# A language-model layer on eight cores: P summed by VectorE, a new order of loads and engines in the head, and the low scales made by GpSimd

**Trace summary.** One profiled execution on the slowest core, in us unless ns is written; L12 is line 12 of the kernel. 1 busy time (PEld: TensorE's weight loads), 2 busy tenths in 40 slices (PEclk: granted clock), 3 DMA queues, 4 the chain that ended last, 5 costly groups with the idle time before them and its releaser, 6 DMA issues.

```text
span 183.6 us, 3181 instructions; the slowest of 8 cores (182.1 to 184.4 us)
## 1 busy us (share of the span) xinstructions
PE 174.0 (95%) x1348; PEld 138.2 (75%) x1348; DVE 134.8 (73%) x185; ACT 86.2 (47%) x105; POOL 7.9 (4%) x18
## 2 busy tenths in 40 slices
PE   7998889998988899999999999999999999999994
PEld 2776668874467897878878787787878878787762
DVE  3447479999797999999999889598787953613113
ACT  3126797434034963756727725553561574111200
POOL 0510002000000100100001001000100000000000
PEclk9999999999999999999999999999999999999999
DMA  5868999991001353623803700800520000000003
GB/s 109 260 187 257 320 336 320 245 224 41 0 4 57 86 118 78 138 44 86 175 0 108 152 0 0 175 0 2 123 52 0 0 4 0 0 4 0 0 0 114
DMA packets 4831, 17.53 MB, mean 95 GB/s; under 512 B 693, under 2 KB 972, under 8 KB 4690
## 3 DMA queue, kind: packets, MB, share of 16 engines
q1 hardware_dynamic: 3456, 11.01, 20.1%
q0 software_dynamic: 1216, 6.33, 16.0%
q10 hardware_dynamic: 146, 0.00, 0.0%
HBM read 10.62 MB, written 0.52 MB: 61 GB/s over the span
## 4 chain that ended last, share of the span: by engine, by line
PE 72%; DVE 11%; DMA 7%; issue 4%; ACT 2%; SPq 2%; POOL 1%; POOLq 0%; DVEq 0%
PE ps L544 43%; PE ps L569 23%; DMA packed_sb<-packed 7%; PE ps L523 4%; PE ps L457 1%; POOL early L268 1%; DVE parts_sb L744 1%; ACT w L299 1%; SPq L227 1%; DVE codes L700 1%; DVE region L807 1%; DVE region L824 1%; DVE x2T L879 1%; DVE region L819 1%; DVE region L829 1%
## 5 line engine op out<-in xcount | busy, mean ns | idle before, releaser
L544 PE MATMUL ps<-x2T,w 128*128 128x256 f16 (+1 forms) x480 | 43.8, 251 | 1.6 <-ACT x2T L364 1.4
L544 PE MATMUL ps<-x2T,early 128*128 128x256 f16 x384 | 43.2, 273 | 0.0
L544 PEld LDWEIGHTS ps<-x2T,w 128*128 128x128 f16 x480 | 38.9, 98 | 5.6 <-ACT x2T L364 1.8
L544 PEld LDWEIGHTS ps<-x2T,early 128*128 128x128 f16 x384 | 37.6, 98 | 4.3
L886 DVE SCALAR_TENSOR_TENSOR region<-region,undo,ps 128x512 f32<-128x512 f32 x16 | 11.9, 745 | 23.2 <-PE ps L544 23.2
L382 ACT ACTIVATE region<-region 128x512 f16<-128x512 f32 x16 | 10.1, 631 | 34.6 <-DVE region L886 34.6
L299 ACT ACTIVATE w<-codes 128x2048 f16<-128x2048 fp8e4 x12 | 22.8, 1900 | 4.1 <-DVE codes L700 4.1
L299 ACT ACTIVATE early<-codes 128x2048 f16<-128x2048 fp8e4 x12 | 22.7, 1896 | 0.0
L569 PE MATMUL ps<-w,region 128*128 128x256 f16 (+1 forms) x144 | 22.1, 308 | 0.0
L569 PE MATMUL ps<-early,region 128*128 128x256 f16 (+1 forms) x144 | 21.8, 308 | 0.0
L480 PE MATMUL ps<-early 128*128 128x256 f32 x80 | 18.9, 382 | 2.3 <-DMA early<-w_in 2.3
(11 more groups left out here) (117 smaller groups left out, 128.4 us busy)
## 6 DMA issues: line engine op xcount, KB each, us to landing
scl<-parts_sb POOLq DMA_DIRECT2D x8, 768.0 KB, 5.5
early<-w_in SPq DMA_DIRECT2D x10, 512.0 KB, 11.5
packed_sb<-packed SPq DMA_DIRECT2D x8, 384.0 KB, 5.0
w_out_sb<-w_out SPq DMA_DIRECT2D x1, 1024.0 KB, 11.9
region<-all_scales SPq DMA_DIRECT2D x1, 768.0 KB, 7.3
early<-p_rows SPq DMA_DIRECT2D x1, 256.0 KB, 3.0
out<-h SPq DMA_DIRECT2D x1, 256.0 KB, 2.1
out<-h SPq DMA_DIRECT2D x2, 128.0 KB, 1.9
```

Source lines behind the costliest of these rows:

```text
L544: last = nc.tensor.matmul(ps[:, GATE_BANK + 2 * b + m, i * TOK + first:i * TOK + first + count], w[:, ws, m, 1 - kt // 2, at:at + P], x2T[ ...
```

**Old kernel.**

- median of the runs: 185.77 us
- profiled execution, its own time: 186.93 us
- its cores' spans: 182.1 to 184.4 us
- granted TensorE clock, all cores: 1.0
- busy, share of the span: PE / DVE / ACT / POOL: 95% / 73% / 47% / 4%
- PE, 55 to 60, 60 to 65, 65 to 70 us: 4.47, 4.20, 5.00 us of 5
- DVE, 35 to 40, 40 to 45, 65 to 70, 70 to 80 us: 4.72, 4.83, 4.88 of 5, 9.98 of 10
- transfers, 20 to 35 us: 312, 333, 327 GB/s in stretches of 5 us

**Task.**

```python
h = einsum('bse,me->bsm', E[token_ids], P)               # 16 x 128 x 512
proj = layernorm(h) @ w_in.T                             # q, k, v, a, g
q = q * rsqrt(mean(q * q, over a head of 32) + RMS_EPS)
k = tanh(k); a = clip(sigmoid(a + 2), 0.6, 0.9995); u = k * v
# chunks of 64:
prefix = cumprod(a); states = prefix * (state + cumsum(u / max(prefix, 1e-6)))
gate = sigmoid(g)
h = h + (gate * (q * memory) + (1 - gate) * v) @ w_out.T
# W = LUT[4-bit code] * scales[row, block of 32]
gate = x @ Wg.T; up = x @ Wu.T                           # x = layernorm(h), 512 -> 4096
h = h + (gelu_tanh(gate) * up) @ Wd.T
```

**Change tried.**

- SyncE's order of loads was p, w_in 0, packed 0, w_in 1, (gathers issued), w_in 2, scales, w_in 3, 4, w_out, packed 1, w_in 5 to 9. It is p, w_in 0, 1, packed 0, w_in 2, 3, (gathers issued), scales, w_in 4, 5, 6, packed 1, w_in 7, 8, 9, w_out.
- The mean of P was four accumulating matmuls; VectorE now sums the four parts and one matmul follows. TensorE's fold(0) comes ahead of the Gram matrix, and folds 1 to 4 come earlier.
- The low part of the scales was three operations of VectorE (multiply and subtract). GpSimd now multiplies three times and subtracts once. The wait for parts_ready moves from value(0) to second_norm(0).
- scales_sb moves out of the buffer that holds vs, into one shared with h, xn2 and x2T.
- VectorE, ScalarE and TensorE have new orders up to the first feed-forward step, among them both projections of tile 0 together, project(1,1) behind turn_x2(0), and ScalarE's converts of group 1 behind x2_high(1).

```diff
@@ -97,9 +97,13 @@
-        h = sb("h", [P, TT, D], F32)
-        x2T = sb("x2T", [P, 2, KT, TOK], F16)
-        xn2 = sb("xn2", [P, TT, D], F32)
+        late = sb("late", [P, 3 * TT * D], F32)
+        h = late[:, 0:TT * D].rearrange("p (t d) -> p t d", t=TT)
+        xn2 = late[:, TT * D:2 * TT * D].rearrange("p (t d) -> p t d", t=TT)
+        x2T = late[:, 2 * TT * D:3 * TT * D].bitcast(F16).rearrange("p (x k s) -> p x k s", x=2, k=KT)
+        scales_sb = late[:, 0:MATS * GW].rearrange("p (m w) -> p m w", m=MATS)
+        grown = late[:, MATS * GW:2 * MATS * GW].rearrange("p (m w) -> p m w", m=MATS)
@@ -138,8 +142,6 @@
-        scales_sb = region[:, UNITS * W:UNITS * W + MATS * GW].rearrange("p (m w) -> p m w", m=MATS)
         emb_t = sb("emb_t", [P, TOK], F32)
@@ -233,17 +236,20 @@
             load_w_in(0)
+            load_w_in(1)
             load_packed(0)
-            load_w_in(1)
+            load_w_in(2)
+            load_w_in(3)
             sp.wait_ge(gathers_issued, 1)
-            load_w_in(2)
             sp.dma_start(flat(scales_sb), all_scales).then_inc(scales_in, 16)
-            load_w_in(3)
             load_w_in(4)
+            load_w_in(5)
+            load_w_in(6)
+            load_packed(1)
+            load_w_in(7)
+            load_w_in(8)
+            load_w_in(9)
             sp.dma_start(flat(w_out_sb), w_out).then_inc(w_out_in, 16)
-            load_packed(1)
-            for j in range(5, N_PIECES):
-                load_w_in(j)
             for g in range(2, GROUPS):
@@ -279,6 +285,13 @@
                                            bass.bass_isa.ReduceOp.max).then_inc(gmax_ready, 1)
+            pool.wait_ge(s_up_ready, 1)
+            for m in range(MATS):
+                nc.gpsimd.tensor_scalar(grown[:, m, :], scales_sb[:, m, :], s_w[:, m:m + 1], None, ALU.mult)\
+                    .then_inc(scales_grown, 1)
+            pool.wait_ge(scales_grown, MATS)
+            pool.wait_ge(high_ready, 1)
+            nc.gpsimd.tensor_tensor(parts_sb[:, 1], grown, parts_sb[:, 0], ALU.subtract).then_inc(parts_ready, 1)
             pool.wait_ge(parts_ready, 1)
@@ -343,11 +356,7 @@
             def value(u):
-                src = piece(u, V)
-                if u == 0:
-                    act.wait_ge(parts_ready, 1)
-                nc.scalar.activation(vs[:, u, :], src, ACT.Copy).then_inc(v_copied, 1)
+                nc.scalar.activation(vs[:, u, :], piece(u, V), ACT.Copy).then_inc(v_copied, 1)
@@ -381,68 +390,84 @@
                     act.wait_ge(step_used, s - INTER_SLOTS + 1)
                 nc.scalar.activation(inter[:, s % INTER_SLOTS, 0, :], th[:, s % 2, :], ACT.Copy).then_inc(inter_hi, 1)
...
+            def scale_scales():
+                act.wait_ge(s_up_ready, 1)
+                act.wait_ge(scales_in, 16)
+                for m in range(MATS):
+                    nc.scalar.activation(parts_sb[:, 0, m, :], scales_sb[:, m, :], ACT.Copy, scale=s_up[:, m:m + 1])\
+                        .then_inc(scales_scaled, 1)
...
             act.dma_start(ids_sb[:, :], ids).then_inc(ids_in, 16)
             act.dma_start(last_row[:, :], table[VOCAB - 1:VOCAB, :]).then_inc(last_in, 16)
             act.wait_ge(ones_ready, 1)
             nc.scalar.activation(warm[:, 0:1], bias[:, 0:1], ACT.Sqrt)
...
+            copy_last_row()
+            copy_gram()
+            copy_wc(0)
+            copy_pt()
+            copy_wc(1)
             copy_emb(0)
-            copy_wc(0)
             copy_emb(1)
             root_first(0)
             root_first(1)
-            copy_wc(1)
+            copy_wc(2)
+            convert(0, 0)
             copy_embs(0)
             copy_embs(1)
-            convert(0, 0)
-            copy_wc(2)
+            copy_wc(3)
+            copy_wc(4)
+            convert(0, 1)
             square_q(0)
-            convert(0, 1)
+            square_q(1)
             root_q(0)
-            square_q(1)
-            copy_wc(3)
-            act.wait_ge(s_up_ready, 1)
-            act.wait_ge(scales_in, 16)
-            for m in range(MATS):
-                nc.scalar.activation(parts_sb[:, 0, m, :], scales_sb[:, m, :], ACT.Copy, scale=s_up[:, m:m + 1])\
-                    .then_inc(scales_scaled, 1)
             root_q(1)
-            copy_wc(4)
             nc.scalar.activation(warm[:, 1:2], bias[:, 0:1], ACT.Sigmoid)
             decay(0)
             copy_wc(5)
+            scale_scales()
             decay(1)
-            convert(0, 2)
             copy_wc(6)
+            value(0)
             key(0)
-            value(0)
             copy_wc(7)
             key(1)
             value(1)
             copy_wc(8)
             copy_wc(9)
-            nc.scalar.activation(sg[:, 0, :], piece(0, G), ACT.Sigmoid).then_inc(g_sig, 1)
-            for t in range(TT):
-                last_gate(t)
+            first_gate()
+            last_gate(0)
+            last_gate(1)
             nc.scalar.activation(warm[:, 2:3], bias[:, 0:1], ACT.Sqrt)
             root_second(0)
             x2_high(0)
+            convert(0, 2)
+            root_second(1)
+            nc.scalar.activation(warm[:, 3:4], bias[:, 0:1], ACT.Gelu_apprx_tanh)
+            x2_high(1)
+            convert(1, 0)
+            convert(1, 1)
             copy_h(0)
-            root_second(1)
-            convert(1, 0)
-            x2_high(1)
             copy_h(1)
-            nc.scalar.activation(warm[:, 3:4], bias[:, 0:1], ACT.Gelu_apprx_tanh)
             for s in range(STEPS):
                 g = s // 2 + 1
                 ffn_gelu(s)
-                if s % 2 == 0 and g < GROUPS:
+                if s % 2 == 0 and 0 < s and g < GROUPS:
                     convert(g, 1)
                 ffn_high(s)
                 if s % 2 == 0 and g < GROUPS:
@@ -456,6 +481,30 @@
...
+            def make_mean():
+                pe.wait_ge(p_summed, 1)
+                nc.tensor.matmul(ps[:, MEAN_BANK, 0:P], mean[:, :], p_sum[:, :], start=True, stop=True)\
+                    .then_inc(mean_made, 1)
...
             def turn_emb(t):
@@ -488,8 +539,15 @@
+            def free_bank(i):
+                u, section = PIECES[i - PIECE_BANKS]
+                used = {Q: q_normed, A: a_sig, K: k_tanh, V: v_copied, G: g_sig}[section]
+                pe.wait_ge(used, u + 1)
             def make_piece(i):
                 pe.wait_ge(wc_copied, i + 1)
+                if i >= PIECE_BANKS:
+                    free_bank(i)
                 for c in range(UC):
@@ -514,15 +576,22 @@
+                pe.wait_ge(pt_copied, 1)
                 pe.wait_ge(q_used, t + 1)
...
             def project(u, t):
+                if u == 0:
+                    pe.wait_ge(w_out_in, 16)
+                    pe.wait_ge(y_ready, 1)
+                else:
+                    pe.wait_ge(y_ready, 2 + t)
                 for c in range(UC):
...
                                             w_out_sb[:, cc, :], start=False, stop=(cc == CT - 1))
-                return last
+                if u == UNITS - 1:
+                    last.then_inc(attn_made, 1)
@@ -546,6 +615,14 @@
                 return last
+            def open_gates(m):
+                if m == 0:
+                    pe.wait_ge(x2_hi, 1)
+                    pe.wait_ge(v_copied, UNITS)
+                pe.wait_ge(w_ready, m + 1)
+                for s in range(FIRST_STEPS):
+                    gate_up(s, 0, SEQ_LEN, m)
@@ -580,83 +657,50 @@
             pe.wait_ge(ones_ready, 1)
             nc.tensor.matmul(ps[:, IOTA_BANK, 0:P], iota[0:1, :], ones[0:1, :], start=True, stop=True)\
                 .then_inc(iota_turned, 1)
-            keep_warm(1)
...
             keep_warm(WARM_SECOND)
-            pe.wait_ge(p_in, 16)
-            for kt in range(KT):
-                last = nc.tensor.matmul(ps[:, MEAN_BANK, 0:P], mean[:, :], p_sb[:, kt, :],
-                                        start=(kt == 0), stop=(kt == KT - 1))
-            last.then_inc(mean_made, 1)
...
+            spread_last_row()
+            make_mean()
+            turn_p()
             fold(0)
+            make_gram()
+            fold(1)
             turn_emb(0)
+            fold(2)
             turn_emb(1)
             make_z(0)
             make_z(1)
-            fold(1)
+            fold(3)
             turn_embs(0)
             turn_embs(1)
-            fold(2)
+            fold(4)
             make_q(0)
-            fold(3)
             make_q(1)
-            fold(4)
+            fold(5)
             make_piece(2)
-            pe.wait_ge(pt_copied, 1)
+            make_piece(3)
+            fold(6)
+            make_piece(4)
+            make_piece(5)
             turn_q(0)
-            make_piece(3)
-            fold(5)
-            pe.wait_ge(q_normed, 1)
-            make_piece(4)
-            fold(6)
-            pe.wait_ge(q_normed, 2)
-            make_piece(5)
             fold(7)
-            pe.wait_ge(a_sig, 1)
             make_piece(6)
+            make_piece(7)
             turn_q(1)
```

(170 more changed lines are left out.)

**Effect.** Slower: a run takes 2.2% more time than it did.

The changed kernel is slower: its time is 1.0221 times that of the kernel before, 95% interval [1.0173, 1.0268], so it is clear that it is slower, though not that it is by over 2%. Its profiled execution took 189.65 us (186.93 before), and the spans of its cores are 185.8 to 187.8 us. The forecast was 181.5 us, within 178.6 to 184.8. In some executions the cores of one die or of both have a lower granted clock throughout and take some 20 us longer; those executions and cores are left out of all figures here.

What follows compares the result with a forecast made beforehand. TensorE's feed-forward matmuls bound the kernel from 65 us, the head before by transfers, then VectorE. Terms 2.5 + 0.9 + 0.8 - 1.9 + 2 = 4.3 us saved gave 181.5 us, range 178.6 to 184.8.

Steps and rivals of the forecast that it cites:

- the forecast's first step: Whole kernel: the change is worth what it takes off the head, up to the gates, and off idle time just behind.
- The low scales leave VectorE: Head, VectorE: low scales' 2.08 us go; with magnitudes(1), 0.93 us, moved ahead of the scans, 3.0 us, 2.5 kept.
- the way to the other side: Head: GpSimd's operations take 6 us or more, slow VectorE, scales arrive late: 187.5 us; slower by over 2%: 0.06.
- 2.5 us sooner: Head, VectorE's chain: of 3.0 us from low scales gone and magnitudes(1) moved, 2.5 us kept for the second gated part.
- the 3 us estimated: Head, loads: last w_in 3 us sooner with w_out and a packed group put later, TensorE's folds then limiting.
- half a microsecond, off the path: Head: P's sum and the gathers move by half a microsecond, off the path.
- 0.9 + 0.8 - 1.9 + 2: Around the gates: opened sum moved 0.9, second tile's gate 0.8, project(1,1) costs 1.9, x2_high(1) and gap give 2 us.

**Why the prediction was wrong.**

The main cause of the slowdown is that the four operations which GpSimd took over held up VectorE's own chain by more than they saved it: with the low scales put back on VectorE, and nothing else, the ratio to the kernel before goes from 1.0221 to 1.0062. Two more losses, each of about 2 us in the traces, are TensorE at half clock behind its waits for that chain, and the new orders ahead of the scans (by the timed ratios only 0.7 us for these). They ate up what the late part of the new orders gained. The forecast was 4.3 us faster, and the kernel is 2.2% slower.

The marks below, in us, are from TensorE's and VectorE's timelines and the spans of the slowest cores. They show where each piece goes. The first statistics are those of the second norm, the gates open with the first matmul of the feed-forward part, and down is the first product of the down weights.

| kernel | projections start | first statistics | gates open | down starts | span |
|---|---|---|---|---|---|
| before | 44.09 | 48.66 | 53.18 | 71.73 | 184.4 |
| changed | 47.55 | 53.60 | 58.21 | 75.18 | 187.8 |
| changed, low scales on VectorE | 45.55 | 51.45 | 56.07 | 73.04 | 185.7 |
| the same, TensorE kept busy | 45.73 | 49.44 | 54.04 | 71.02 | 183.7 |
| before, late orders alone | 43.73 | 47.44 | 52.06 | 69.10 | 181.8 |

Behind the last mark every one of them has 112.6 to 112.7 us left. So the forecast's first step, that the change is worth what it does to the head and to the gaps right behind it, was right.

1. **The low scales leave VectorE: the step that failed.** The forecast's sum counted 2.08 us as saved and put nothing for what GpSimd's work costs VectorE. It named that cost only as the way to the other side, with a chance of 0.06: GpSimd takes "6 us or more", slows VectorE meanwhile, and the scales reach scl late. GpSimd needed 6.08 us for the three multiplications and 3.34 us for the subtraction. VectorE never waited for scl: the first load landed 6.1 us after its issue at 41.0 us, and the operation that reads it started at 48.92 us, right behind the one ahead of it. What hurt was VectorE's own operations: the first memory scan took 4.00 us and not 1.22 us. From the first prefix product to query_memory(0) VectorE needed 12.0 us (31.06 to 43.08 us), and 7.9 us (33.21 to 41.09 us) without GpSimd's work beside it: 4.1 us lost for 2.08 us saved. With the low scales back on VectorE, and its 2.08 us with them, the projections start 2.0 us sooner (45.55 and not 47.55 us), and the ratio goes from 1.0221 to 1.0062. GpSimd's part alone in the kernel before made that kernel 2.7% slower, a fall of the clock included. The Trainium skill, "SBUF — State Buffer", section "Who interferes with whom", says that a VectorE instruction with two SBUF inputs contends with a GpSimd instruction that reads SBUF, and that the issue order decides who blocks. For the subtraction the trace agrees: the memory scan reads two SBUF tensors, was issued behind the subtraction, and ended 1.1 us after it, about its own 1.22 us. Beside the multiplications it was mixed: both prefix scans, which read two SBUF tensors as well, took 1.23 and 1.22 us there, as alone, while the clamp with one SBUF input took 0.90 us on the slowest core, and 0.43 us alone. No run tells the two apart.

2. **The clock: missing from the forecast.** Its sum holds no term for the clock. With the changed orders TensorE has nothing to do between the first half of the last piece and the opened sum. It idled 5.26 us in the changed kernel and 3.22 us with the low scales on VectorE, where the kernel before had no gap above 0.73 us between 36 and 48 us. After either gap the granted clock was 0.50, that is 1.2 GHz, and eight projections took 6.01 and 5.86 us; at 1.0, 2.4 GHz, they take 3.67 us. Filling both waits with matmuls on zeros, with the low scales on VectorE, kept the clock at 1.0 and took the ratio from 1.0062 to 0.995: 2.0 us. In the changed kernel itself the clock fell in all eight cores, but rose again sooner in some: on cores 4 and 6 the eight projections took 3.67 us and the spans are 186.0 and 185.8 us, on core 5 6.01 us and 187.8 us. Filling only about half of the 5.26 us, with 2.54 us of matmuls, did not keep the clock up in any core that can be compared. The orders are not the only way to such a gap: with GpSimd's part alone in the kernel before, TensorE idled 2.31 us, and the granted clock was 0.50 behind it.

3. **The new early orders: 2.5 us sooner was forecast for VectorE's chain, and they delayed it.** The last fold did come sooner, ending at 37.3 us and not at 40.6 us, near the 3 us estimated. It bought nothing, because VectorE was what ended the head. The forecast set the gathers aside as "half a microsecond, off the path". Their landing went from 3.2 to 6.9 us after issue, behind two more w_in pieces: TensorE first used them at 14.01 us and not at 11.77 us, and the gathers stand in the changed kernel's chain of waits. q moved from 16.86 to 20.55 us, behind the fifth fold and not the third. ScalarE scaled the scales only after q's roots, a table load and the first decay. VectorE's prefix products so began at 33.2 us in the kernel with the low scales back on VectorE, and at 29.8 us in the kernel before. Of these 3.5 us VectorE won back about 2, and the projections still start 1.5 us later (45.55 against 44.09 us). Moving the wait for the gathers forward repaired the landing (3.3 us) but made the kernel slower, ratio 1.0189: the fifth fold, ahead of q, then waited 1.36 us for its load, and q started at 23.60 us. How much is due to the load order, and how much to the order of folds, was not separated further.

4. **The late orders: right.** Both projections of the first tile together, the second tile's gate behind the first statistics, and ScalarE's converts behind the second x2T had the forecast's terms 0.9 + 0.8 - 1.9 + 2, or 1.8 us. Alone in the kernel before they take the slowest core from 184.4 to 181.8 us, 2.6 us, of which 0.4 us was there before the projections began; the timed ratio is 0.9912 [0.9867, 0.9956], 1.6 us, so the size holds too. The gates then open at 52.06 us and not at 53.18 us, and the stretch from there to the first product of the down weights is 17.0 us and not 18.6 us.

The sum, from the spans, one step at a time: the late orders alone take the kernel before from 184.4 to 181.8 us (-2.6). The early orders, with the loads, P's sum and the moved buffer, make 183.7 us of it, TensorE being kept busy (+1.9). Without the added matmuls the clock falls, and it is 185.7 us (+2.0). GpSimd's work makes it 187.8 us (+2.1). That is +3.4 us. The early orders' share is the least certain: by the timed ratios (0.995 against 0.9912) it is 0.7 us, with overlapping intervals.

**What to carry to other kernels.**

Work moved from VectorE to GpSimd is only free if it runs while VectorE is idle, or while nothing waits for VectorE: price both what GpSimd takes and what VectorE's operations take beside it. Before an in-order list puts a wait ahead of ready work, read how long TensorE will idle there, since the matmuls behind a gap can run at half clock (here behind 3.22 us of idle time, not behind 0.73 us). And give each part of a rearrangement its own run: here the late orders alone made the kernel 0.9% faster, inside a change that made it 2.2% slower.

**What the runs showed of the hardware.**

GpSimd started its multiplications long after they could start. Their factors were written by 25.0 us, and the first one began at 31.21 us, 10.5 us after the all-reduce of the maxima ended. In the kernel before with GpSimd's part alone the factors were there at 21.6 us and the start was at 31.75 us, 11.1 us after that all-reduce. Over all cores of the two kernels it was 10.4 to 12.5 us. So the start seems to go by the all-reduce and not by VectorE's factors. The first all-reduce moved as well: on the slowest core it began 9.5 us after the operation ahead of it in the changed kernel (18.69 us), and 10.3 us after it in the other kernel with arithmetic on GpSimd (6.7 us on another of its cores), but at once (9.3 to 9.4 us) in the kernels without. The trace has two instructions that change GpSimd's configuration at 20.6 and 20.7 us:

```profile
L290 POOLq MODIFY_POOL_CONFIG  x2: 85/85/85, 20.6 to 20.7; - x2
```

The likely reading is that code is loaded between the two kinds of work. The Trainium skill, "GPSIMD Engine Reference", section "2.1 Instruction dispatch", tells of a load of about 6 us at the first call of a freshly loaded kernel, with no instruction of its own in the profile. The gap measured here is longer than that. No run separated it. By an estimate from these times it had a price: started at 25.0 us, the three multiplications would have ended at 31.1 us, and the subtraction, whose other input was ready at 30.8 us, would have ended near 34.5 us, beside the prefix scans and ahead of the memory scan. No run tested this.
